# Tile loads, pad transfers, row scatters and the late plan of a fused attention and expert kernel, put in another order

**Profile.** How to read it: one execution, slowest core, us unless ns; L and a number is a source line. 1 busy time by engine, 2 the same in 40 slices (tenths; PEclk the granted TensorE clock), 3 DMA queues, 4 the chain that set the end, 5 groups by cost and what they waited for, 6 DMA issues and landing times. The chain is left out here.

```text
span 571.5 us, 11594 instructions
## 1 busy us (share of the span) xinstructions
PE 522.5 (91%) x2774; PEld 339.7 (59%) x2776; DVE 415.2 (73%) x1139; ACT 253.7 (44%) x820; POOL 261.3 (46%) x196
## 2 busy tenths in 40 slices
PE   9999999999999999998988979799999999999900
PEld 4666666776666776665554546466666666666500
DVE  0668877777877777788776858678888888788812
ACT  2665565666565666554634313233333333333300
POOL 1411555444455544455326455354545555455520
PEclk9999999999999999999999989999999999999965
DMA  6914554344554444554405484745555555555469
GB/s 208 322 75 141 180 170 125 125 152 149 179 179 133 130 134 149 171 169 160 129 29 99 68 199 68 165 63 86 90 94 93 80 93 95 89 84 93 56 160 309
DMA packets 55166, 75.60 MB, mean 132 GB/s; under 512 B 8530, under 2 KB 45906, under 8 KB 54866
## 3 DMA queue, kind: packets, MB, share of 16 engines
q1 hardware_dynamic: 40690, 55.96, 32.9%
q0 software_dynamic: 14448, 19.31, 19.9%
HBM read 49.39 MB, written 28.23 MB: 136 GB/s over the span
## 5 line engine op out<-in xcount | busy, mean ns | idle before, releaser
L601 PE MATMUL bank<-We,xT 128*128 x316 | 149.8, 596 | 0.0
L410 POOL TENSOR_TENSOR kM<-kT,small 128x1024 f32<-128x1024 f32 x32 | 60.0, 1896 | 130.5 <-ACT kT L809 130.5
L796 ACT ACTIVATE P<-P,nmax 128x128 f32<-128x128 f32 x256 | 92.1, 393 | 47.4 <-DVE nmax L927 47.2
L643 PE MATMUL bank<-We,PT 128*128 x316 | 83.6, 388 | 3.0 <-ACT PT L833 2.6
L415 POOL DMA_INDIRECT x_sorted<-x,slot_row x64 | 63.9, 998 | 39.1 <-DVE x L1044 22.2
L601 PEld LDWEIGHTS bank<-We,xT 128*128 128x128 f32 x316 | 54.4, 192 | 37.9 <-issue 37.8
L823 ACT ACTIVATE xT<-bank 128x256 f32<-128x256 f32 x79 | 30.3, 383 | 93.1 <-PE bank L594 93.1
L559 PE MATMUL bank<-kM,qT 128*128 128x512 f32 x128 | 64.9, 612 | 0.0
L643 PEld LDWEIGHTS bank<-We,PT 128*128 128x128 f32 x316 | 54.7, 192 | 9.9 <-issue 5.6
L803 ACT ACTIVATE PT<-bank 128x512 f32<-128x512 f32 x64 | 37.9, 592 | 29.5 <-PE bank L566 28.7
L442 POOL DMA_INDIRECT out_rows<-WqT,kM x20 | 31.9, 1594 | 34.0 <-DVE WqT L1066 29.8
(11 more groups left out here) (144 smaller groups left out, 903.9 us busy)
## 6 DMA issues: line engine op xcount, KB each, us to landing
We<-in_experts SPq DMA_DIRECT2D x16, 768.0 KB, 5.3
kM<-x_sorted SPq DMA_DIRECT2D x70, 136.5 KB, 2.6
be<-in_expert_biases SPq DMA_DIRECT2D x16, 384.0 KB, 6.4
W<-in_W SPq DMA_DIRECT2D x16, 256.0 KB
x_sorted<-in_pad_tile SPq DMA_DIRECT2D x17, 136.5 KB, 3.5
more_rows<-xb SPq DMA_DIRECT2D x1, 2176.0 KB, 9.1
xT<-in_xT SPq DMA_DIRECT2D x16, 128.0 KB
xrow<-in_x SPq DMA_DIRECT2D x16, 128.0 KB
```

The costliest lines, as they stand in the source:

```text
L410: pool.tensor_tensor(out=kM[:, c], in0=kT[:, c, :].unsqueeze(1).broadcast_to([128, CH, S]), in1=kmask[:].unsqueeze(2).broadcast_to([128, C ...
L601: return pe.matmul(GU[par][:], xgT[par][:, c * 128:(c + 1) * 128], We[:, bass.ds(e * WE + c * 2 * D, 2 * D)], start=(c == 0), stop=(c == C ...
L643: m = pe.matmul(YB[par][:, 0:H], hhT[par][:, c * 128:(c + 1) * 128], We[:, bass.ds(e * WE + (C * 2 * D + c * H), H)], start=(c == 0), stop ...
L796: m = act.activation(P[:, g, n, :], P[:, g, n, :], ACT.Exp, bias=nmax[:, g, n:n + 1], accum_out=summed)
```

**Old kernel.**

- time, median of 3 runs (range): 573.34 us (570.86 to 573.74)
- the profiled execution: its time, its span: 573.35 us, 571.5 us
- busy share PE, DVE, ACT, POOL: 91%, 73%, 44%, 46%
- tile loads `kM<-x_sorted`: KB each, median us from issue to landing: 136.5, 2.6
- pad transfers `x_sorted<-in_pad_tile`: KB each, median us to landing: 136.5, 3.5
- row adds from 300 to 400 us: POOL us each, median us to landing: 1.6, 4.1

**Task.**

```python
x = x + attn(adapter_linear(x, W, A, Bm, scalings, itok_0_6), Wq, bq, Wk, bk, Wv, bv, Wo, bo)
x = x + ffn(batched_linear(x, itok_0_15, W2, b2), router, gate_up, down)
# x: (16, 128, 256) f32; attention: 16 heads, causal, one sequence of 128 rows for each batch entry
# ffn: 16 experts of width 256, top 4 of 16 for each row
logits = x @ router_weight.T + router_bias
top_val, top_idx = jax.lax.top_k(logits, 4)
scores = zeros_like(logits).at[arange(T)[:, None], top_idx].set(softmax(top_val))
gate_up = einsum('th,ehd->etd', x, gate_up_proj) + gate_up_bias[:, None, :]
gate = minimum(gate_up[..., ::2], 7); up = clip(gate_up[..., 1::2], -7, 7)
out = einsum('etd,edh->eth', (up + 1) * gate * sigmoid(1.702 * gate), down_proj) + down_bias[:, None, :]
out = (out * scores.T[:, :, None]).sum(axis=0)
```

**Change tried.** The 16 pad transfers stood in two blocks of eight on SyncE's queue, before the loads of tiles 16 to 23 and before those of tiles 24 to 31. Now two stand behind each load of tiles 24 to 31. The row scatters of entry 14 went out before the first row add; now they alternate with the adds of tiles 4 to 7, and those of entry 15 move from the adds of tiles 9 to 12 to those of tiles 11 to 14. The ranking, counting and planning steps of the last entries on VectorE move to later tiles and are spread over more of them, the static part of the tile loop grows from 16 to 24 tiles, and in the seam the operations of TensorE, ScalarE and VectorE stand in another order.

```diff
@@ -38,7 +38,7 @@
...
 PLAN_STEP = EARLY_B + 2
-STATIC = 2 * RING
+STATIC = 3 * RING
 PADROWS = 128
@@ -327,20 +327,28 @@
...
+            def load_one(k, u, block):
+                wait(sp, s_added[u % 2], k * (RING // 2 * 16) + (u // 2 - 3) * 16)
+                sp.dma_start(xg[u], x_tiles[bass.ds(block, 1)].rearrange("o p w -> (o p) w")).then_inc(s_loaded[u], 16)
+
             def load(k):
...
                     if not isinstance(k, int) or RING * k + u < NT:
-                        wait(sp, s_added[u % 2], k * (RING // 2 * 16) + (u // 2 - 3) * 16)
-                        sp.dma_start(xg[u], x_tiles[bass.ds(v[u], 1)].rearrange("o p w -> (o p) w")).then_inc(s_loaded[u], 16)
-
-            def pad_behind(lo, hi):
-
-                _, v = nc.values_load_multi_w_load_instructions(
-                    first_pad[0:1, lo:hi], engines=(mybir.EngineType.SP,), min_val=0, max_val=TCOLS * 128 - 128,
+                        load_one(k, u, v[u])
+
+            def load_and_pad(k):
+
+                v = planned(mybir.EngineType.SP, 1, k, 0, RING, TCOLS - 1)
+                sp.wait_ge(s_tinit, 16)
+                sp.wait_ge(s_first_pad, 1)
+                _, behind = nc.values_load_multi_w_load_instructions(
+                    first_pad[0:1, 0:E], engines=(mybir.EngineType.SP,), min_val=0, max_val=TCOLS * 128 - 128,
                     skip_runtime_bounds_check_because="a count is at most the rows kept for an expert less 128")
-                for i in range(hi - lo):
-                    sp.dma_start(x_sorted[bass.ds(v[i], 128)], a["pad_tile"]).then_inc(s_pads, 16)
+                for u in range(RING):
+                    load_one(k, u, v[u])
+                    for e in (2 * u, 2 * u + 1):
+                        sp.dma_start(x_sorted[bass.ds(behind[e], 128)], a["pad_tile"]).then_inc(s_pads, 16)
@@ -362,12 +370,8 @@
...
             load(1)
-            sp.wait_ge(s_tinit, 16)
-            sp.wait_ge(s_first_pad, 1)
-            pad_behind(0, E // 2)
             load(2)
-            pad_behind(E // 2, E)
-            load(3)
+            load_and_pad(3)
@@ -429,7 +433,8 @@
...
-            steps(pool, -1, B + 1, 3, B - 1, step)
+            steps(pool, -1, B, 3, B - 1, step)
+            residual(B - 1, (B - 1) % 2, B // 2 - 1)
@@ -443,14 +448,19 @@
...
-            for t in range(SCATTER_AT):
+            def scatter_between(b, first):
+                stand_alone(pool, (z["slotrow_done"], b + 1), (z["token_done"], b + 1), (z["gate_done"], b + 1))
+                for j in range(TOPK):
+                    scatter_one(b, b % 2, j)
+                    add(first + j)
+
+            for t in range(SCATTER_AT[0]):
                 add(t)
-
-            stand_alone(pool, (z["slotrow_done"], B), (z["token_done"], B), (z["gate_done"], B))
-            for j in range(TOPK):
-                scatter_one(B - 1, (B - 1) % 2, j)
-                add(SCATTER_AT + j)
-            for t in range(SCATTER_AT + TOPK, NT):
+            scatter_between(B - 2, SCATTER_AT[0])
+            for t in range(SCATTER_AT[0] + TOPK, SCATTER_AT[1]):
+                add(t)
+            scatter_between(B - 1, SCATTER_AT[1])
+            for t in range(SCATTER_AT[1] + TOPK, NT):
                 add(t)
@@ -659,14 +669,6 @@
...
                     scores(i, 3)
-                if first_tiles(i):
-
-                    pe.wait_ge(s_plan, PLAN1_TILES)
-                    pe.wait_ge(z["oT_done"], i)
-                    for w in range(2):
-                        m = pe.matmul(M[0][0:1, w * (PLAN_AT + EARLY):(w + 1) * (PLAN_AT + EARLY)], tile_of[:, w:w + 1],
-                                      ident[:, 0:PLAN_AT + EARLY], start=True, stop=True)
-                    m.then_inc(s_planrow, 1)
                 if proj:
@@ -675,11 +677,20 @@
...
                     t_wo(i - 1)
+                if first_tiles(i):
+
+                    pe.wait_ge(s_plan, PLAN1_TILES)
+                    for w in range(2):
+                        m = pe.matmul(M[0][0:1, w * (PLAN_AT + EARLY):(w + 1) * (PLAN_AT + EARLY)], tile_of[:, w:w + 1],
+                                      ident[:, 0:PLAN_AT + EARLY], start=True, stop=True)
+                    m.then_inc(s_planrow, 1)
                 if attn:
...
                 if tail:
+                    if first_tiles(i):
+                        pe.wait_ge(s_plan, PLAN1)
                     t_x1T(i - 1, q)
@@ -703,14 +714,14 @@
...
                 if tail:
+                    if first_tiles(i):
+                        early_experts.append(experts_of(mybir.EngineType.PE, 0))
                     t_x2T(i - 1, q)
...
                     xt(0, 0, 0, 0)
-                    pe.wait_ge(s_plan, PLAN1)
-                    early_experts.append(experts_of(mybir.EngineType.PE, 0))
                 if proj:
@@ -733,27 +744,24 @@
...
             xt(2, 0, 2, 0)
-            gate_up(1, 1, e(1))
+            gate_up_half(1, 1, e(1), 0)
             t_wo(B - 1)
+            gate_up_half(1, 1, e(1), 1).then_inc(f["gu_ready"], 1)
             xt(3, 1, 3, 0)
-            pe.wait_ge(z["evac_done"], B * G)
-            ht(0, 0)
             t_x1T(B - 1, 1)
...
             xt(4, 0, 4, 0)
-            ht(1, 1)
+            pe.wait_ge(z["evac_done"], B * G)
+            ht(0, 0)
             gate_up_half(3, 1, e(3), 0)
...
             t_lg(B - 1)
-            xt(5, 1, 5, 0)
-            ht(2, 0)
+            ht(1, 1)
             pe.wait_ge(z["lg_done"], B)
...
             pe.wait_ge(z["x1_done"], B)
-            down(1, 1, e(1))
-            gate_up(4, 0, e(4))
@@ -766,11 +774,11 @@
...
-            for u in range(5, RING):
-                tstep(u, u, 0, lambda back, u=u: e(u - back))
-            e = experts_of(mybir.EngineType.PE, 1)
-            for u in range(RING):
-                tstep(RING + u, u, 1, lambda back, u=u: e(u - back))
+            for t in range(4, STATIC):
+                u = t % RING
+                if u == 0:
+                    e = experts_of(mybir.EngineType.PE, t // RING)
+                tstep(t, u, t // RING, lambda back, u=u: e(u - back))
             pe.wait_ge(s_plan, PLAN2)
@@ -874,18 +882,18 @@
             act.activation(scratch[:], small[:, 0:1], ACT.Sigmoid)
+            xt_out(2, 0)
             sig(0, 0)
-            xt_out(2, 0)
+            xt_out(3, 1)
+            evac(two(x1T), M[0][:, 0:C * S], "x1T_ready", "x1T_done", B - 1, "x2_ready", B - 1)
             sig(1, 1)
-            xt_out(3, 1)
-            ht_out(0, 0)
-            evac(two(x1T), M[0][:, 0:C * S], "x1T_ready", "x1T_done", B - 1, "x2_ready", B - 1)
             sig(2, 0)
             xt_out(4, 0)
+            ht_out(0, 0)
+            evac(two(x2T), M[0][:, 0:C * S], "x2T_ready", "x2T_done", B - 1, "lg_ready", B - 1)
             ht_out(1, 1)
-            evac(two(x2T), M[0][:, 0:C * S], "x2T_ready", "x2T_done", B - 1, "lg_ready", B - 1)
+            xt_out(5, 1)
             sig(3, 1)
-            xt_out(5, 1)
             ht_out(2, 0)
@@ -998,6 +1006,8 @@
...
                     .then_inc(z["dtop_done"], 1)
+
+            def choose_mask(b):
                 wait(dve, z["topi_done"], b + 1)
@@ -1046,6 +1056,8 @@
...
                 wait(dve, f["gu_ready"], t + 1)
+                if isinstance(t, int):
+                    wait(dve, f["hh_done"], t - 1)
                 g2 = gu[par][:].rearrange("p k d -> p (k d)")
@@ -1107,9 +1119,11 @@
...
-            def skipped(per_expert):
+            def skip(per_expert):
                 so_far()
                 then(dve.tensor_tensor(out=past[:], in0=past[:], in1=per_expert[:], op=ALU.mult))
+
+            def skipped():
                 so_far()
@@ -1168,23 +1182,28 @@
...
                 if first_tiles(i):
+                    early_tile()
+                if proj:
+                    xa_out(i + 1, q, qh)
+                if attn:
+                    masked(i, 2)
+                if plan_step(i):
+                    running_count()
+                if first_tiles(i):
+                    in_range()
+                if tail:
+                    x1_out(i - 1, q, th)
+                if plan_step(i):
+                    experts_past()
+                if attn:
+                    maximum(i, 2)
+                if first_tiles(i):
                     assert n[0] == PLAN1_TILES
...
                     assert n[0] == PLAN1
-                if proj:
-                    xa_out(i + 1, q, qh)
-                if attn:
-                    masked(i, 2)
-                if plan_step(i):
-                    running_count()
-                if tail:
-                    x1_out(i - 1, q, th)
-                if plan_step(i):
-                    experts_past()
-                if attn:
-                    maximum(i, 2)
+                if attn:
                     softmax(i, 3)
@@ -1192,29 +1211,26 @@
...
                 if plan_step(i):
-                    skipped(ntilef)
+                    skip(ntilef)
                 if attn:
                     evac(i, 0)
```

(75 more changed lines are left out.)

**Forecast.** The prediction took TensorE as the bound in the expert stage, at 3.02 us a tile. Its sum was 573.3 - 14 - 1.5 + 2.5 = 560.3, say 560.5 us, 8 in 10 between 556 and 567.

**Outcome.** The kernel now needs 2.8% less time.

The kernel after takes 556.08 us (median of 4 runs, 554.40 to 558.76) against 572.17 us before (median of 4). The ratio is 0.9722, 95% interval 0.9668 to 0.9776: 16.1 us less. The kernel before was executed again beside the experiments, with medians of 572.39 and 573.74 us in two sets, and each experiment is compared with the set that it was measured beside.

The account below looks back on a forecast made before the run.

Parts of the forecast that it names:

- 14 us of waits for tile loads that go: Expert stage: TensorE's three waits for tile loads, before tiles 8, 16 and 24, disappear, together 14 us.
- 1.5 us from the seam and the routing steps: The seam and the thinner late routing on VectorE give a little more, 1.5 us, a guess that no row fixes.
- 2.5 us given back by pads between the loads: Slower adds and loads for tiles 24 to 31, and tile 32's load waiting for the last pads, cost 2.5 us.
- 11.1 us: Tiles 15 to 18 and 23 to 25: the pad blocks cost 6.0 and 5.1 us, slower work after each wait included.
- The third of them, before tile 8: Wait of about 2.8 us before tile 8, from first row adds started after four row scatters; it goes too.
- The estimate of the DMA share: Two pads between tile loads add 0.3 to a DMA share of 0.56: near 0.9 for eight tiles.
- The load of tile 32, which waits for the last pads: Part of the 2.5 us given back: this load waits for the last pads; no size of its own.
- The way to no gain that the forecast described: DMA engines over capacity, late adds, tiles 24 to 34 over 4.4 us each, tiles 5 to 18 stretched: about 577 us; slower 0.03.

**Why the prediction was right, and where two of its terms missed.**

The forecast was 560.5 us, in a range of 556 to 567, with a gain of 13 us made of three terms: 14 us of waits for tile loads that go, 1.5 us from the seam and the routing steps, and 2.5 us given back by pads between the loads. Measured was a gain of 16.1 us (572.17 to 556.08, ratio 0.9722). The cause of most of it was read rightly. That the time still fell inside the range was luck: it is 0.1 us above the lower bound, because two terms missed in the same direction.

**The main cause is that tile loads no longer stand behind eight pad transfers.** With SyncE's part of the change made alone in the kernel before, the time fell by 9.9 us (572.39 to 562.46, interval 7.0 to 12.3 us less), and TensorE's two waits went; with the two blocks put back into the kernel after it rose by 10.5 us, to 566.57. The profile before had TensorE idle 3.7 and 3.2 us before tiles 16 and 24, and the forecast read more out of it than these 6.9 us, 11.1 us, by comparing the distances of the tiles with the steady 3.02 us. The way of reading was right: three microseconds of work behind each wait ran at a granted clock of 0.58 and 0.50, and behind the second the four matmuls of a tile's `gate_up` take 2.86 us against 1.88. The size was a little high: with the pads alone moved the first stretch, tiles 15 to 18, still took 9.87 us and not 9.06, so the two blocks cost 5.2 and 5.1 us of the trace, 10.4 together. In three other kernels that kept both blocks the first stretch took 15.3 to 16.7 us against 15.10, so the cost also differs between executions.

**The 14 us of load waits was right in its parts and a little high in size.** The third of them, before tile 8, was put down to the first row add, which GpSimd began only after four row scatters. With GpSimd's order alone changed the first add started 5.1 us earlier, tile 8 opened 3.16 us after tile 7 instead of 6.15, and the time fell by 2.2 us (ratio 0.9959, 0.9934 to 0.9984). Of the 3.0 us, 0.9 came back in that kernel between tiles 8 and 15. In the whole change the three stretches gained 5.7, 4.9 and 3.1 us in the traces, 13.7 together; the two parts made alone gave 9.9 and 2.2 us, 12.1 together.

**One step that failed: 2.5 us given back by the interleaved pads.** The estimate of the DMA share was fair, near 0.9 forecast and 0.83 measured from 345 to 372 us. But tiles 25 to 31 follow each other at exactly 3.02 us: loads in that stretch land after a median of 2.6 us, as in the whole kernel (2.5), and row adds after 3.8 to 5.1 us (medians of their groups), inside the 6 us that an accumulator has. The margin did shrink: the load of tile 26 went out only 3.6 us before its use, where 4.8 was usual. What came back is 0.48 us between tiles 25 and 34. The load of tile 32, which waits for the last pads, went out at 373.41 us, 2.2 us before tile 32 opened, and that tile opened 0.2 us late, so this part of the step was real and small. The way to no gain that the forecast described, tiles 24 to 34 at over 4.4 us each, did not appear; at 4.4 us a tile its own figures add up to 576 us, where the forecast has 577.

Another 0.99 us was lost between tiles 18 and 23. Of this 0.46 us falls in one step in which TensorE does the four matmuls for the late plan, which moved there from tile 16, and 0.54 us in a step in which VectorE was busy for 3.36 of 3.56 us with plan operations in between. The spread of the plan bought next to nothing by itself: from tile 8 to tile 23 the kernel after takes 47.99 us, and the kernel before with the pads alone moved 48.12. The move of the pads made room for it: with the blocks put back, SyncE stood 3.2 us before the first pad because the counts were now later, and tile 16 waited 7.0 us, not 3.7.

**The step that was sized too small: 1.5 us from the seam and routing, a guess without a row; the traces show 5.4 us there.** Of this 2.4 us lie between tiles 0 and 7, where the new order of the three engines took out 1.6 us that TensorE waited for VectorE's result of one of the first tiles; that part was not isolated by a run. The other 3.0 us lie before tile 0. Of them 1.4 to 1.5 us belong to the one profiled execution of the kernel before, whose granted clock fell to 0.67 behind a wait of 1.8 us; two other kernels with the same wait kept 1.00 and opened tile 0 that much earlier. The wait itself, the other 1.4 to 1.6 us, comes from something the forecast did not see. Two VectorE operations on 128x1 elements took 1.11 and 1.82 us in the kernel before, where they ran beside GpSimd's multiplications of kM (259.19 to 262.94 us; the second operation ended at 262.95), and 0.15 and 0.16 us after, where the change has them in the next step. With these two alone moved ahead of GpSimd's work, they took 0.16 us each, TensorE's wait of 1.8 us for v went, and the time fell by 3.0 us (ratio 0.9947, 0.9924 to 0.9970), more than the wait. The clock that some executions lose behind it may be the difference; the traces show it in one execution of three. Moving the operation that TensorE waited for, the copy of v, ahead of the others instead gave nothing (ratio 1.0024): TensorE then waited 1.1 and 1.2 us for the next two results of VectorE. The Trainium skill, page "SBUF — State Buffer", section "Who interferes with whom", states that a VectorE instruction with two SBUF inputs contends with a GpSimd instruction that reads SBUF, and that the one that comes second is blocked until the first ends. The traces agree: both operations have two inputs in SBUF, and each lasted about until one of GpSimd's two multiplications was over, while a copy out of PSUM beside such multiplications took its usual 0.29 us.

**Issue time or bytes?** The forecast left open why a load behind eight pads is late. Eight pads took SyncE 5.6 us to issue, against 2 us of slack between a load's landing and its use. SyncE's timeline in the kernel before, the load of tile 15, the first block and the loads from tile 16 on:

```profile
327.19 0.33 SPq L335 DMA_DIRECT2D WkT<-x_sorted  x1
328.33 5.63 SPq L343 DMA_DIRECT2D x_sorted<-in_pad_tile  x8
334.68 20.33 SPq L335 DMA_DIRECT2D kM<-x_sorted  x7
```

Sixteen one-row transfers in the same place, 17 KB in all, took SyncE 12.5 us and made TensorE wait 8.4 us with the DMA engines under half busy; so issue time alone does it. A single transfer of the bytes of eight pads took 0.76 us to issue, and the load behind it still landed after 9.2 us and cost a wait of 4.4 us; so bytes ahead of a load probably do it too, though two pads and late row adds shared the engines with it. For the real blocks the trace of the kernel before puts most on issue: the load of tile 16 went out 7.5 us after that of tile 15, where the kernel after has 3.2, and then took 3.7 us to land instead of 2.5. The Trainium skill, page "DMA: Bandwidth & Descriptors", section "Issuing engines are not separate DMA queues", says that starting DMAs from several engines saves only the sequencer's time, which it calls usually small beside the transfer. Here a load took 0.33 us of SyncE and 2.6 us to land, and a pad 0.5 and 3.7, so one is small; eight in a row are not.

**What the parts do not explain.** The three single changes add up to 15.1 us (9.9, 2.2 and 3.0) of the 16.1. The rest is within the uncertainty of the four ratios, which is several microseconds for the first of them alone. What the new order in the seam gave, and what the late plan and the load of tile 32 took back, lies in it; no run holds them apart.

**What to carry to other kernels.**

Side work on a queue that also feeds the bottleneck belongs in small pieces behind each load, and a piece may take what a load's period leaves: here two transfers, 1.3 of 3.02 us of issue and a DMA share of 0.83, cost the eight tiles beside them nothing and the load that waits for all of them 0.2 us, while eight in a row cost 5 us a time. Price a stall by the distance of like instructions before and after it, not by the idle time in the list of waits (here the list has 6.9 us, the distances give 11.1, the trace without the blocks 10.4, and the run 9.9). When an engine waits for VectorE, look through what VectorE did in the microseconds before for an operation that lasts longer than its shape allows, rather than at the operation that is waited for.

**What the runs showed of the hardware that was not expected.**

- A transfer from DRAM to DRAM costs SyncE more to issue when it is one row than when it is 128: 0.73 us against 0.52 (0.78 and 0.70 from one to the next in a burst), and a tile load into SBUF 0.33.
- A VectorE operation on 128x1 elements can take 1.82 us instead of 0.16 beside a GpSimd multiplication of 128x1024 elements.
- Through 8.4 us of idle time, in the kernel with the one-row transfers, TensorE's granted clock fell to 0.50 (1.2 GHz) at about 330 us and was still there at 339 us, 4.6 us into its new work; from tile 16 to 17 it took 5.58 us instead of 3.02.
- The same short wait does not always cost the clock. Behind TensorE's wait of 1.8 us for v the kernel before had a granted clock of 0.67 from 270 to 275 us, and four matmuls took 2.77 us; in two kernels with the same wait and the same instructions of TensorE the clock stayed at 1.00, and they took 1.88 and 1.92 us.
